# Layer 3 of a graph network: the hidden layer of its edge MLP computed during layer 1, groups of six columns, 32 scans in a row

## The diff under test

The hidden layer `relu(W1 h + b1)` of all edges is computed during layer 1: SyncE loads the edge features in half blocks of 3,328 edges, TensorE multiplies 512 of them at a time, ScalarE does the relu and stores the result (64 values an edge) in device memory. Layer 3 loads it block by block and computes only the 256 weights, in groups of six columns, eight groups of six and one of four, into two buffers of three PSUM banks. The products of GpSimd move to VectorE; ScalarE copies the edge attributes and the block's part of the scans' mask to PSUM. The products are formed with two wide multiplications and one reduction for each group, the reduction of a group behind the multiplications of the next, and the rows' buffer is handed back before the first group. The 32 scans of a block follow its last group, instead of lying between the groups of the next block. The columns of the second weight matrix are put in another order by the host. Several semaphores of other layers are merged, which is left out below.

```diff
-GT = 4
+GT = 6
 LC = 13
-NG = T // GT
-SCANS = 3
+GROUPS = [slice(t, min(t + GT, T)) for t in range(0, T, GT)]
+NG = len(GROUPS)
+HALF = T * P // 2
+HSTEP = 512
+NH = -(-HALF // HSTEP)
...
         l1_carry = take(F)
         l1_zero = take(ZCH)
+        l1_ef = [take(HALF)[0:F, :] for _ in range(2)]
+        l1_h = [take(HALF)[0:MLP, :] for _ in range(2)]
...
+        l3_w_ps = [half(4 * q, GT * WN).rearrange("p (n k) -> p n k", k=4 * MUL) for q in range(2)]
+        l3_sh_ps = [half(3 + 4 * s, 4 * T).rearrange("p (t k) -> p t k", k=4) for s in range(2)]
+        l3_cont_ps = [half(3 + 4 * s, 5 * T)[:, 4 * T:5 * T] for s in range(2)]
+        hid_ps = [half(5 + 2 * s, 512)[0:MLP, :] for s in range(2)]
...
+            def features_load(b, s):
+                for n in range(2):
+                    part = lambda ap: ap[:, bass.ds(b * (T * P) + n * HALF, HALF)]
+                    with sp.If(is_unsorted == 0):
+                        rows = part(given["ef_t"])
+                        sp.wait_ge(HID["done"][n], b * NH)
+                        sp.dma_start(l1_ef[n], rows).then_inc(HID["ef_loaded"][n], 16)
+                    with sp.Else():
+                        rows = part(by_rank_ef)
+                        sp.wait_ge(HID["done"][n], b * NH)
+                        sp.dma_start(l1_ef[n], rows).then_inc(HID["ef_loaded"][n], 16)
...
+            def hidden_load(b, s):
+                part = hidden_dram[:, bass.ds(b * (T * P), T * P)]
+                sp.wait_ge(L3["combined"], b)
+                sp.dma_start(l3_h[s][0:MLP, :], part).then_inc(L3["h_loaded"][s], 16)
             store_table(3)
-            edge_blocks(L3, l3_idx, l3_sh, "edge_attr4", l3_sums, 3, mlp_load)
+            for s in range(2):
+                sp.wait_ge(HID["stored"][s], 16 * NB)
+            edge_blocks(L3, l3_idx, l3_sh, "edge_attr4", l3_sums, 3, hidden_load)
             finish()
...
+            gather_blocks(3, L3, l3_rows, l3_idx)
             finish_layer(3, L3, F)
...
+            def hidden_block(b):
+                for n in range(2 * NH):
+                    q, (m, k) = n % 2, divmod(n, NH)
+                    cols = slice(k * HSTEP, min(HALF, (k + 1) * HSTEP))
+                    if k == 0:
+                        act.wait_ge(HID["stored"][m], b * 16)
+                    act.wait_ge(HID["done"][q], b * NH + n // 2 + 1)
+                    act.activation(l1_h[m][:, cols], hid_ps[q][:, 0:cols.stop - cols.start], ACT.Relu,
+                                   bias=w_mlp1[0:MLP, MLP:MLP + 1]).then_inc(HID["taken"][q], 1)
+                    if k == NH - 1:
+                        for p in range(2):
+                            act.wait_ge(HID["taken"][p], b * NH + (n + 2 - p) // 2)
+                        act.dma_start(hidden_dram[:, bass.ds(b * (T * P) + m * HALF, HALF)], l1_h[m])\
+                           .then_inc(HID["stored"][m], 16)
...
+                    hidden_block(2 * i + s)
...
+            def stage_rows(i, s):
+                act.wait_ge(L3["carry_ready"], 2 * i + s)
+                act.wait_ge(L3["edge_loaded"][s], i * 16 + 16)
+                act.activation(l3_cont_ps[s], cont[:, bass.ds((2 * i + s) * T, T)], ACT.Copy)
+                act.activation(l3_sh_ps[s], l3_sh[s], ACT.Copy).then_inc(L3["staged"][s], 1)
+                act.wait_ge(L3["gathered"][s], i * (16 * T) + 16 * T)
+                act.activation(l3_factors[s][:, :, 2 * MUL:3 * MUL], l3_rows[s][:, :, 0:MUL], ACT.Copy)\
+                   .then_inc(L3["staged"][s], 1)
...
             with act.Fori(0, NPAIR) as i:
-                for n in range(2 * NG):
-                    q, turn = n % 2, i * NG + n // 2
-                    act.wait_ge(L3["h_done"][q], turn + 1)
-                    act.wait_ge(L3["w_done"][q], turn)
-                    act.activation(l3_h[q][0:MLP, :], bank[q][0:MLP, 0, :], ACT.Relu, bias=w_mlp1[0:MLP, MLP:MLP + 1])\
-                       .then_inc(L3["h_taken"][q], 1)
+                for s in range(2):
+                    stage_rows(i, s)
...
+            with pe.Fori(0, NB) as b:
+                for n in range(2 * NH):
+                    q, (m, k) = n % 2, divmod(n, NH)
+                    cols = slice(k * HSTEP, min(HALF, (k + 1) * HSTEP))
+                    if k == 0:
+                        pe.wait_ge(HID["ef_loaded"][m], b * 16 + 16)
+                    pe.wait_ge(HID["taken"][q], b * NH + n // 2)
+                    pe.matmul(hid_ps[q][:, 0:cols.stop - cols.start], w_mlp1[0:F, 0:MLP], l1_ef[m][:, cols],
+                              start=True, stop=True).then_inc(HID["done"][q], 1)
             carry(L1["rows_free"], NB + 2, l1_carry)
...
-                def hidden(n):
-
+                for n in range(2 * NG):
                     q, turn = n % 2, i * NG + n // 2
                     s, g = divmod(n, NG)
                     if g == 0:
...
+                        pe.wait_ge(L3["h_loaded"][s], i * 16 + 16)
                     pe.wait_ge(L3["w_taken"][q], turn)
-                    for t in range(GT):
-                        last = pe.matmul(flat(bank[2 + q])[:, t * WN:(t + 1) * WN], l3_h[q][:, t * P:(t + 1) * P],
-                                         w_mlp2[:, :], start=True, stop=True)
+                    w = l3_w_ps[q].rearrange("p n k -> p (n k)")
+                    for n, t in enumerate(range(T)[GROUPS[g]]):
+                        last = pe.matmul(w[:, n * WN:(n + 1) * WN], l3_h[s][:, t * P:(t + 1) * P], w_mlp2[:, :],
+                                         start=True, stop=True)
                     last.then_inc(L3["w_done"][q], 1)
             carry(L3["carry_ready"], NB + 1, l3_carry)
...
+            def reduce_group(s, n, i):
+                g, q = n % NG, n % 2
+                count = (GROUPS[g].stop - GROUPS[g].start) * MUL
+                at_n = GROUPS[g].start * MUL
+                v.wait_ge(L3["w_taken"][q], i * NG + n // 2 + 1)
+                v.tensor_reduce(l3_red[:, at_n:at_n + count, :].rearrange("p n k -> p (n k)"),
+                                l3_prods[q][:, 0:count, :].rearrange("p n (k i) -> p (n k) i", i=MUL), AX.X, ALU.add)\
+                 .then_inc(L3["reduced"], 1)
+            def tensor_product(i, s):
+                rows, sh, factors = l3_rows[s], l3_sh_ps[s], l3_factors[s]
+                v.wait_ge(L3["gathered"][s], i * (16 * T) + 16 * T)
+                v.wait_ge(L3["staged"][s], i * 2 + 1)
+                run(v.tensor_tensor(l3_dot, rows[:, :, MUL:F].rearrange("p t (i m) -> p t i m", m=3),
+                                    bc(sh[:, :, 1:4], [P, T, MUL, 3], 2), ALU.mult))
+                v.tensor_tensor(factors[:, :, 0:MUL], rows[:, :, 0:MUL], sh[:, :, 0:1].to_broadcast([P, T, MUL]), ALU.mult)
+                v.wait_ge(L3["staged"][s], i * 2 + 2)
+                v.tensor_tensor(l3_vec, rows[:, :, MUL:F].rearrange("p t (i m) -> p t m i", m=3),
+                                sh[:, :, 0:1].unsqueeze(3).to_broadcast([P, T, 3, MUL]), ALU.mult)\
+                 .then_inc(L3["rows_free"], 1)
+                run(v.tensor_reduce(factors[:, :, MUL:2 * MUL], l3_dot, AX.X, ALU.add))
+                v.wait_ge(L3["rows_free"], 2 * i + s + 3)
+                vec = l3_vec.rearrange("p t m i -> p t (m i)")
+                for g, cols in enumerate(GROUPS):
+                    n, size = s * NG + g, cols.stop - cols.start
+                    q, turn = n % 2, i * NG + n // 2
+                    w = l3_w_ps[q][:, 0:size * MUL, :]
+                    prods = l3_prods[q][:, 0:size * MUL, :].rearrange("p (t o) k -> p t o k", o=MUL)
+                    v.wait_ge(L3["w_done"][q], turn + 1)
+                    v.wait_ge(L3["reduced"], i * (2 * NG) + max(n - 1, 0))
+                    v.tensor_tensor(prods[:, :, :, 0:3 * MUL],
+                                    w[:, :, 0:3 * MUL].rearrange("p (t o) k -> p t o k", o=MUL),
+                                    bc(factors[:, cols, :], [P, size, MUL, 3 * MUL], 2), ALU.mult)
+                    v.tensor_tensor(prods[:, :, :, 3 * MUL:6 * MUL],
+                                    w[:, :, 3 * MUL:4 * MUL].unsqueeze(2).to_broadcast([P, size * MUL, 3, MUL]),
+                                    bc(vec[:, cols, :], [P, size, MUL, 3 * MUL], 2), ALU.mult).then_inc(L3["w_taken"][q], 1)
+                    if g:
+                        reduce_group(s, n - 1, i)
+                reduce_group(s, s * NG + NG - 1, i)
+                v.wait_ge(L3["reduced"], i * (2 * NG) + (s + 1) * NG)
+                red = l3_red.rearrange("p (t o) k -> p t o k", o=MUL)
+                v.tensor_tensor(l3_msg[:, :, 0:MUL], red[:, :, :, 0], red[:, :, :, 1], ALU.add)
+                run(v.tensor_tensor(l3_turned, red[:, :, :, 2:3].to_broadcast([P, T, MUL, 3]),
+                                    bc(sh[:, :, 1:4], [P, T, MUL, 3], 2), ALU.mult))
+                v.tensor_tensor(l3_msg[:, :, MUL:F].rearrange("p t (o m) -> p t o m", m=3),
```

(110 more changed lines are left out.)

134 lines of the change are left out of this document (49 added, 85 removed).

## What the kernel has to compute

```python
h = jax.nn.relu(edge_feat @ W1 + b1)                       # 32 -> 64
w = (h @ W2 + b2).reshape(e, 4, MUL, MUL)                  # 64 -> 256, MUL = 8
s_e = s[src]; v_e = v[src]
m0 = ALPHA * (einsum('ei,eio->eo', s_e * sh0[:, None], w_000) + C110 * einsum('eim,em,eio->eo', v_e, sh1, w_110))
m1 = ALPHA * (einsum('ei,em,eio->eom', s_e, sh1, w_011) + einsum('eim,eio->eom', v_e * sh0[:, None, None], w_101))
out0 = segment_sum(m0, dst); out1 = segment_sum(m1, dst)
```

## The kernel as it stood

| | |
|---|---|
| time, median of 3 runs | 10365.5 us (10365.24 to 10368.24) |
| the profiled execution's own time | 10364.36 us |
| its span in the profile | 10362.5 us |
| busy: PE, DVE, ACT, POOL | 2671.9, 5367.5, 881.3, 7524.3 us |
| share of the chain that ended last: PE, DVE, issue, POOL | 18%, 8%, 4%, 2% |
| moved by DMA | 587.16 MB, 57 GB/s |

### Its profile

The page is one execution under the profiler, slowest core; times in us unless marked ns, Lnnn a source line. Parts: engine busy times, 40 slices in busy tenths (PEclk is TensorE's granted clock), DMA queues, the critical chain, the costliest instruction groups (busy, mean ns, idle before and its releaser), DMA issues. The chain is left out here.

```text
span 10362.5 us, 43185 instructions
## 1 busy us (share of the span) xinstructions
PE 2671.9 (26%) x6744; PEld 1462.6 (14%) x6744; DVE 5367.5 (52%) x10192; ACT 881.3 (9%) x981; POOL 7524.3 (73%) x7615
## 2 busy tenths in 40 slices
PE   3300000000000000010000000000049999999993
PEld 2200000000000000010000000000034444444441
DVE  9705111122111111122666666679928888888894
ACT  0000000000000000000111111104421111111110
POOL 6777777767777777777777777747757777777774
PEclk9999999999999999985555555555555555555555
DMA  1442111112111111112333333323311111111111
GB/s 32 14 15 57 28 28 28 28 28 52 53 53 53 53 53 53 53 39 71 106 106 106 106 106 106 106 79 140 145 33 29 33 40 33 36 36 33 39 33 24
DMA packets 383727, 587.16 MB, mean 57 GB/s; under 512 B 223463, under 2 KB 316643, under 8 KB 361848
## 3 DMA queue, kind: packets, MB, share of 16 engines
q0 software_dynamic: 232160, 148.47, 10.3%
q1 hardware_dynamic: 91624, 353.83, 9.8%
q10 hardware_dynamic: 59824, 83.85, 3.3%
HBM read 348.50 MB, written 237.17 MB: 57 GB/s over the span
## 5 line engine op out<-in xcount | busy, mean ns | idle before, releaser
L544 POOL DMA_INDIRECT arena<-tab,arena x4992 | 4730.1, 948 | 1518.1 <-issue 1512.9
L544 POOL DMA_INDIRECT arena<-tab_src,arena x1664 | 1572.5, 945 | 502.2 <-issue 502.2
L931 PE MATMUL psum<-w_mlp,arena 65*128 65x256 f32 x3328 | 1566.5, 653 | 113.6 <-DVE arena L1415 113.6
L931 PEld LDWEIGHTS psum<-w_mlp,arena 65*128 65x128 f32 x3328 | 1052.7, 331 | 985.4 <-issue 733.0
L1207 DVE TENSOR_TENSOR arena<-arena,psum 128x1664 f32<-128x1664 f32 x32 | 60.4, 1888 | 1794.4 <-DMA arena<-tab,arena 1794.4
L920 PE MATMUL psum<-arena,w_mlp 32*64 32x512 f32 x832 | 813.0, 1082 | 1.0 <-DVE x_sb L1004 1.0
L868 PE MATMUL psum<-arena,from_left 128*128 128x32 f32 x6 | 1.9, 412 | 2831.7 <-DVE arena L978 2236.3
L1237 DVE TENSOR_TENSOR_SCAN arena<-psum,arena 128x52 f32<-128x52 f32 x2048 | 447.3, 300 | 370.1 <-DMA arena<-fill 370.1
L898 PE MATMUL psum<-diag,ones 128*128 128x128 f32 x8 | 2.1, 441 | 2239.3 <-DVE diag L1278 2239.3
L1140 DVE TENSOR_TENSOR arena<-arena 128x52 f32 x32 | 8.1, 252 | 1047.4 <-DMA arena<-tab,arena 1044.5
L1415 DVE TENSOR_TENSOR arena<-psum,arena 128x256 f32<-128x256 f32 x1248 | 535.9, 482 | 0.0
(11 more groups left out here) (232 smaller groups left out, 5307.6 us busy)
## 6 DMA issues: line engine op xcount, KB each, us to landing
arena<-tab,arena POOLq DMA_INDIRECT x4992, 2.4
sums<-arena SPq DMA_DIRECT2D x96, 832.0 KB, 3.9
fill<-arena ACTq DMA_DIRECT2D x32, 1664.0 KB, 5.8
arena<-in_edge_attr SPq DMA_DIRECT2D x32, 1664.0 KB
arena<-fill SPq DMA_DIRECT2D x32, 1664.0 KB, 7.9
message_logits<-arena SPq DMA_DIRECT2D x32, 1664.0 KB, 11.7
arena<-message_logits SPq DMA_DIRECT2D x32, 1664.0 KB, 7.6
sums<-arena ACTq DMA_DIRECT2D x32, 884.0 KB, 3.7
```

The lines of the kernel that those rows point to most:

```text
L544: pool.indirect_dma_start(out=to, out_offset=None, in_=table, in_offset=bass.IndirectOffsetOnAxis(ap=idx, axis=0)).then_inc(done, 16)
L931: last = pe.matmul(flat(bank[2 + q])[:, t * WN:(t + 1) * WN], l3_h[q][:, t * P:(t + 1) * P], w_mlp2[:, :], start=True, stop=True)
```

## Measured

New time over old: 0.968, so faster.

| | before | after |
|---|---|---|
| time, median of 4 runs each | 10366.87 us (10365.24 to 10368.28) | 10034.67 us (10032.7 to 10036.84) |
| ratio, 95% interval | | 0.968 [0.9663, 0.9696] |
| span in the profile | 10362.5 us | 10030.9 us |
| a block of layer 3, end to end | 76.3 us | 66.0 us |
| layer 3, first gather to last scan | 2510.7 us | 2174.4 us |

The kernel became 332 us faster. Layer 3 gives 336 us of it (7,709.97 to 10,220.68 us before, 7,715.24 to 9,889.65 after), and 5 us are lost before layer 3.

A forecast was written before the change was run, and what follows sets the result against it. Three nearly full engines bound layer 3; afterwards gathers should, at about 65.8 us a block: 10.5 less, 336 us over 32 blocks, plus 10 to 15 from the last block, giving 10,020 us, range 9,985 to 10,115.

The forecast's parts named there:

- the rows freed early: Layer 3: handing the rows back early in the block lets gathers follow one another; no separate size given.
- The gathers set the pace after the change: Layer 3: GpSimd's 65.4 us of gathers set the pace, about 65.8 us a block, VectorE two microseconds behind.
- Taking the multiplications off GpSimd matters: Layer 3: products leave GpSimd, which keeps 65.4 us a block, and VectorE takes them on; no separate gain given.
- Taking the hidden matmul out of layer 3 matters: Layer 3: 813 us of hidden matmul move to layer 1, leaving TensorE 49 us a block instead of 74.
- VectorE's block: Layer 3: 47,000 elements take 54.6 us, with 32 scans in a row 61.7, with the gap 63.4 us.
- The gap of 3.4 us once in two blocks: Layer 3, VectorE: a 3.4 us gap once in two blocks raises its block from 61.7 to 63.4 us.
- Layer 1 hides the moved work: Layer 1, paced by its own gathers, should hide 32 relu blocks, their 54 MB of stores and the matmuls.
- The 10 to 15 us that the last block was to save: End of layer 3: the last block, done by VectorE alone after the last gather, gives back some 10 to 15 us more.

## Review

### Why the prediction was right, and the steps of it that were not

The forecast was 10,020 us, and 10,034.7 us were measured. It was right in direction and size; one step failed (the rows freed early) and two terms were off. The main cause of the gain is that a block of layer 3 fell from 76.3 to 66.0 us; 32 blocks give 329 of the 336 us by which layer 3 became shorter. Before, three engines were nearly full in a block: TensorE with 74 us of matmuls; GpSimd with 65.4 us of gathers, 6.4 us of multiplications and 1.5 us of waiting for rows; VectorE with 67.6 us. All three were relieved together. TensorE no longer computes the hidden layer there (44.7 us are left), GpSimd issues its gathers one behind the other and sets the pace (65.7 us), and VectorE is busy for 60.1 us. For TensorE and GpSimd, runs that undid one relief show that it was needed; for VectorE only the busy times of the traces speak.

- **The gathers set the pace after the change.** This held. GpSimd's issue alone fills 65.7 of the 66.0 us, VectorE idles 4.5 us a block waiting for rows, and with 48 instead of 52 gathers a block fell to 61.9 us and the kernel to 0.956 of the time before.
- **Taking the multiplications off GpSimd matters.** This held. With the three multiplications back on GpSimd and the rest of the change kept, a block took 73.0 us and the kernel 0.990 of the time before: about 225 of the 332 us were gone, and the trace shows 7.5 us between two blocks' gathers, 1.5 us of waiting for rows and the rest multiplying.
- **Taking the hidden matmul out of layer 3 matters.** This held. With TensorE given nearly as much work in layer 3 as before (31 of 52 columns computed twice, 71.2 us of matmuls a block) a block took 79.8 us, and the kernel 1.012 of the time before, 455 us more than the changed kernel. Part of that price belongs to the new order of the scans and not to the hidden layer: TensorE waited 8.4 us a block for VectorE, which runs the block's end and 32 scans in a row, against 3.6 us a block before the change. No run separates the two. The prices of undoing one relief cannot be added: each holds while the others stand, and the largest bound decides.
- **The rows freed early, "so that gathers can follow one another".** This step failed. With the rows handed back after the last group the kernel took 0.9677 of the time before, against 0.968, and a block 65.9 us. VectorE is done with the rows 5 us before GpSimd wants them even then. GpSimd's wait for VectorE before the change, 2.6 us a block, is gone with the late hand-back too, so it came with the slower block.
- **VectorE's block.** Counting elements and adding the scans gave 61.7 us, and 61.7 us is what VectorE takes where it does not wait for rows. That it fits to the tenth is partly luck: VectorE is busy for 60.1 us a block, and the count left no room for its short waits between groups. The gap of 3.4 us once in two blocks, added to that, did not come, so VectorE is some 4 us behind the gathers and not two. TensorE was left with 44.7 us a block and not 49, without effect, as it waits for VectorE.
- **What the new form of VectorE's products is worth** stands in no step of the prediction. VectorE was busy for 67.6 us a block. About 3.5 us of these it lost against GpSimd's multiplications (three additions took 5.4 us a block on average, and 1.80 us when GpSimd had none to do), and the multiplications that it took over take 3.9 us. By an estimate from these numbers the old form would need 67.6 - 3.5 + 3.9 = 68 us a block without any wait, more than the 66.0 us of the gathers, and VectorE would set the pace. So the two wide multiplications and one reduction for six columns are a third condition of the gain; no run put the old form back.
- **Layer 1 hides the moved work.** This held: its own gathers went on at the same pace under 641 us more of matmuls and 260 us more of ScalarE work, and the trace became about 2 us later in it.
- **The size.** The forecast came out 15 us low. A gather took 961 ns on average instead of the 949 of before, and 66.0 us a block came out instead of 65.8 (7 us in all). The 10 to 15 us that the last block was to save beyond that came to about 7 (336 less 329): VectorE came to the last block 2.7 us after its rows had landed, since the rows of the block before had landed 8.7 us behind their last gather's issue and VectorE still had that block in hand. And layer 3 began 5 us later: 1.5 us of that stand before layer 1, about 2 us come in it, and where the rest comes from was not followed.
- **What the prediction did not mention** is the copy of the scans' mask in PSUM. It is worth about 123 us: with the mask read from SBUF and the rest of the change kept, the kernel took 0.980 of the time before, and one gather of a block stood for 5.6 us behind the row of scans. The row of scans and the copy seem to belong together: the kernel before read its mask from SBUF, but ran the scans three at a time, and its gathers averaged 949 ns. The scans three at a time were not tried in the changed kernel.

### What to carry to other kernels

Where several engines are nearly full in a loop, the relief of one is worth little while the others stay full, and the price of undoing it later can exceed the whole gain; work out each engine's time per turn of the loop, and look for the next one behind the bound. Work that depends on inputs alone can be moved to a stage whose engines idle, if the pace there is set by something that it does not touch. Where GpSimd issues gathers, try a long row of VectorE operations with one operand in PSUM: for the 32 scans here that was worth about 123 us.

### What was not expected of the hardware

- A row of back-to-back scans with both operands in SBUF can hold a gather's issue to its end: one issue took 5.60 us, until 0.8 us after the last scan of a row of 7.1 us. It does not hold every gather: the one in front, begun 1.0 us into the row, took 1.02 us. Single operations of this kind cost little: 1.57 and 1.31 us instead of 0.95 us for two gathers beside two additions with both operands in SBUF (0.90 and 1.46 us long), each once in a block.
- Gathers beside a large load land with the load. In the changed kernel the load of the block's hidden layer (1.7 MB, 11.3 us from issue to landing) is issued at 9,029.76 us; the last gather's issue ends at 9,032.9, and its rows release ScalarE at 9,041.33, 11.6 us behind the load's issue and 8.4 us behind the gather's. With the rows handed back late the load lay nearer to the end of the gathers (9,023.22 us, 1.9 us ahead of it instead of 3.2), and the rows came 11.4 us behind the load again, 9.5 us behind the last gather's issue. Where the load had been issued 14 us or more ahead, the rows came soon: 1.5 us behind the last gather's issue in the run with the scans' mask in SBUF (load at 9,018.18), 1.4 us in the run with 48 gathers (load at 9,001.19), and 1.4 us in the last block of the changed kernel, which has no load beside it. So the load is the likely cause; no run moved it alone. It costs little here, as VectorE has 4 us a block to spare. The last gather and the landing, ScalarE's first use of the rows, in the run with the mask in SBUF:

```profile
9031.36 0.94 POOL L567 DMA_INDIRECT arena<-tab,arena  x1 [0.30 <-issue]
...
9033.81 0.55 ACT L845 ACTIVATE arena<-arena 128x416 f32<-128x416 f32 x1 [69.26 <-DMA arena<-tab,arena]
```

- The hidden matmul of 512 columns took 1058 ns in layer 1 at a granted clock of 0.97 (the level of 2.4 GHz) and 1082 ns in layer 3 before, at 0.50 (1.2 GHz). Its ends are modelled in this profile; by these rows the move to layer 1 did not make the matmul much cheaper; what it gained is that layer 1 had room for it.
